# Moving the layer-norm statistics of two sub-chunks from a chunk's start into the projection stream before it

### What is the reference?

```python
xn = _layernorm(x)                       # x: (8, 2048, 4096) f32
s = attention(xn, Wq, Wk, Wv, Wo)        # 32 query heads, 8 key/value heads of 128, RoPE, causal
g = silu(lora_moe(xn, A, B, Wr))         # 4 experts of rank 16, top 2
return x + s * g

def _layernorm(x, axis=-1, eps=1e-5):
    m = jnp.mean(x, axis=axis, keepdims=True)
    v = jnp.var(x, axis=axis, keepdims=True)
    return (x - m) / jnp.sqrt(v + eps)
```

### What does the change do?

The two functions for the transfer and for the statistics are lifted out of the chunk loop. The sums and the spread scale now share one PSUM tile (`prp`) per slot where they had two (`sx`, `rbp`). For the second chunk, the transfers of sub-chunks 0 and 1 are issued behind blocks 38 and 41 of the first chunk, and their statistics behind blocks 42 and 45, in two PSUM tiles of their own (`pre_ps`). The second chunk then skips the statistics of these two and only normalises them.

```diff
--- before.py
+++ after.py
@@ -261,63 +261,65 @@
         b_lgb = _Buf("lgb"); b_lgnat = _Buf("lg_nat"); b_gtsc = _Buf("gt_sc")
         b_gtbfn = _Buf("gt_bfn"); b_gatesT = _Buf("gatesT"); b_g4 = _Buf("g4_bf")
 
+        NS = NHB * SUB
+
+        def rec_xch(sub, c0):
+            sl_ = sub % 2
+            t0c = c0 + sub * SUB
+            in_ap = bass.AP(xT, t0c, [[S, 128], [128 * S, NHB], [1, SUB]])
+            sch.dma("gd", f"xch{sl_}",
+                    lambda g, o=xsq[sl_][:, 0:NS], i=in_ap: g.dma_start(o, i),
+                    reads=[dbuf["xT"]], writes=[b_xa[sl_]])
+
+        def rec_stats(sub, c0, prp_t, b_prp_t):
+            sl = sub % 2
+            sch.op("sc", lambda s, o=xsq[sl][:, NS:2 * NS], i=xsq[sl][:, 0:NS]:
+                   s.activation(o, i, AF.Square),
+                   reads=[b_xa[sl]], writes=[b_xs[sl]])
+            for hb in range(NHB):
+                rhs = bass.AP(xsq[sl], hb * SUB, [[2 * NS, 128], [NS, 2], [1, SUB]])
+                sch.op("pe", lambda t, o=prp_t[0:1, 0:2 * SUB], l=ones_col, r=rhs,
+                       st=(hb == 0), sp=(hb == NHB - 1):
+                       t.matmul(o, l, r, start=st, stop=sp),
+                       reads=[b_const, b_xa[sl], b_xs[sl]], writes=[b_prp_t])
+            stp, b_stp = stat[sl], b_stat[sl]
+            sbp, b_sbp = statb[sl], b_statb[sl]
+            m = stp[0:1, 0:SUB]; ex2 = stp[0:1, SUB:2 * SUB]
+            var = stp[0:1, 2 * SUB:3 * SUB]; lnv = stp[0:1, 5 * SUB:6 * SUB]
+            sch.op("ve", lambda v, o=stp[0:1, 0:2 * SUB], i=prp_t[0:1, 0:2 * SUB]:
+                   v.tensor_scalar(o, i, INVH_c, None, ALU.mult),
+                   reads=[b_prp_t, b_cf], writes=[b_stp])
+            sch.op("ve", lambda v, o=var, a=m, bb=m:
+                   v.tensor_tensor(o, a, bb, ALU.mult), reads=[b_stp], writes=[b_stp])
+            sch.op("ve", lambda v, o=var, a=ex2, bb=var:
+                   v.tensor_tensor(o, a, bb, ALU.subtract), reads=[b_stp], writes=[b_stp])
+            sch.op("sc", lambda s, o=lnv, i=var: s.activation(o, i, AF.Ln, bias=EPS_c),
+                   reads=[b_stp, b_cf], writes=[b_stp])
+            sch.op("sc", lambda s, o=sbp[0:1, 0:SUB], i=lnv:
+                   s.activation(o, i, AF.Exp, scale=NHALF_c),
+                   reads=[b_stp, b_cf], writes=[b_sbp])
+            sch.op("ve", lambda v, o=sbp[0:1, SUB:2 * SUB], i0=m, i1=sbp[0:1, 0:SUB]:
+                   v.scalar_tensor_tensor(o, i0, NEG1_c, i1, ALU.mult, ALU.mult),
+                   reads=[b_stp, b_sbp, b_cf], writes=[b_sbp])
+            sch.op("pe", lambda t, o=prp_t[:], l=ones_row, r=sbp[0:1, 0:2 * SUB]:
+                   t.matmul(o, l, r, start=True, stop=True),
+                   reads=[b_const, b_sbp], writes=[b_prp_t])
+            sch.op("sc", lambda s, o=rbnb[sl][:], i=prp_t[:]: s.copy(o, i),
+                   reads=[b_prp_t], writes=[b_rbnb[sl]])
+
         for c in range(NCH):
             c0 = c * CH
 
             with ExitStack() as pa:
-                sx = [pa.enter_context(nc.psum_tensor(f"sx{c}_{i}", [1, 2 * SUB], F32)) for i in range(2)]
-                rbp = [pa.enter_context(nc.psum_tensor(f"rbp{c}_{i}", [128, 2 * SUB], F32)) for i in range(2)]
-                b_sx = [sch.new_psum_buf(f"sx{i}") for i in range(2)]
-                b_rbp = [sch.new_psum_buf(f"rbp{i}") for i in range(2)]
-
-                NS = NHB * SUB
-
-                def rec_xch(sub):
-                    sl_ = sub % 2
-                    t0c = c0 + sub * SUB
-                    in_ap = bass.AP(xT, t0c, [[S, 128], [128 * S, NHB], [1, SUB]])
-                    sch.dma("gd", f"xch{sl_}",
-                            lambda g, o=xsq[sl_][:, 0:NS], i=in_ap: g.dma_start(o, i),
-                            reads=[dbuf["xT"]], writes=[b_xa[sl_]])
+                prp = [pa.enter_context(nc.psum_tensor(f"prp{c}_{i}", [128, 2 * SUB], F32)) for i in range(2)]
+                b_prp = [sch.new_psum_buf(f"prp{i}") for i in range(2)]
 
                 if c == 0:
-                    rec_xch(0); rec_xch(1)
+                    rec_xch(0, c0); rec_xch(1, c0)
                 for sub in range(NSUB):
                     sl = sub % 2
-                    sch.op("sc", lambda s, o=xsq[sl][:, NS:2 * NS], i=xsq[sl][:, 0:NS]:
-                           s.activation(o, i, AF.Square),
-                           reads=[b_xa[sl]], writes=[b_xs[sl]])
-                    sxp, b_sxp = sx[sl], b_sx[sl]
-                    for hb in range(NHB):
-                        rhs = bass.AP(xsq[sl], hb * SUB, [[2 * NS, 128], [NS, 2], [1, SUB]])
-                        sch.op("pe", lambda t, o=sxp[0:1, 0:2 * SUB], l=ones_col, r=rhs,
-                               st=(hb == 0), sp=(hb == NHB - 1):
-                               t.matmul(o, l, r, start=st, stop=sp),
-                               reads=[b_const, b_xa[sl], b_xs[sl]], writes=[b_sxp])
-                    stp, b_stp = stat[sl], b_stat[sl]
-                    sbp, b_sbp = statb[sl], b_statb[sl]
-                    m = stp[0:1, 0:SUB]; ex2 = stp[0:1, SUB:2 * SUB]
-                    var = stp[0:1, 2 * SUB:3 * SUB]; lnv = stp[0:1, 5 * SUB:6 * SUB]
-                    sch.op("ve", lambda v, o=stp[0:1, 0:2 * SUB], i=sxp[0:1, 0:2 * SUB]:
-                           v.tensor_scalar(o, i, INVH_c, None, ALU.mult),
-                           reads=[b_sxp, b_cf], writes=[b_stp])
-                    sch.op("ve", lambda v, o=var, a=m, bb=m:
-                           v.tensor_tensor(o, a, bb, ALU.mult), reads=[b_stp], writes=[b_stp])
-                    sch.op("ve", lambda v, o=var, a=ex2, bb=var:
-                           v.tensor_tensor(o, a, bb, ALU.subtract), reads=[b_stp], writes=[b_stp])
-                    sch.op("sc", lambda s, o=lnv, i=var: s.activation(o, i, AF.Ln, bias=EPS_c),
-                           reads=[b_stp, b_cf], writes=[b_stp])
-                    sch.op("sc", lambda s, o=sbp[0:1, 0:SUB], i=lnv:
-                           s.activation(o, i, AF.Exp, scale=NHALF_c),
-                           reads=[b_stp, b_cf], writes=[b_sbp])
-                    sch.op("ve", lambda v, o=sbp[0:1, SUB:2 * SUB], i0=m, i1=sbp[0:1, 0:SUB]:
-                           v.scalar_tensor_tensor(o, i0, NEG1_c, i1, ALU.mult, ALU.mult),
-                           reads=[b_stp, b_sbp, b_cf], writes=[b_sbp])
-                    sch.op("pe", lambda t, o=rbp[sl][:], l=ones_row, r=sbp[0:1, 0:2 * SUB]:
-                           t.matmul(o, l, r, start=True, stop=True),
-                           reads=[b_const, b_sbp], writes=[b_rbp[sl]])
-                    sch.op("sc", lambda s, o=rbnb[sl][:], i=rbp[sl][:]: s.copy(o, i),
-                           reads=[b_rbp[sl]], writes=[b_rbnb[sl]])
+                    if not (c == 1 and sub < 2):
+                        rec_stats(sub, c0, prp[sl], b_prp[sl])
                     rb_bc = bass.AP(rbnb[sl], 0, [[2 * SUB, 128], [0, 4], [1, SUB]])
                     nb_bc = bass.AP(rbnb[sl], SUB, [[2 * SUB, 128], [0, 4], [1, SUB]])
                     for hb in range(0, NHB, 4):
@@ -331,8 +333,8 @@
                                v.tensor_tensor(o, a, bb, ALU.add),
                                reads=[b_xs[sl], b_rbnb[sl]], writes=[b_xnT])
                     if sub + 2 < NSUB:
-                        rec_xch(sub + 2)
-                sch.fence_psum(b_sx[0], b_sx[1], b_rbp[0], b_rbp[1])
+                        rec_xch(sub + 2, c0)
+                sch.fence_psum(b_prp[0], b_prp[1])
                 if debug:
                     for hb in range(NHB):
                         dap = bass.AP(xnT_dump, hb * 128 * S + c0, [[S, 128], [1, CH]])
@@ -494,6 +496,9 @@
                 rot_ps = pqk.enter_context(nc.psum_tensor(f"rotp{c}", [128, CH], F32))
                 b_sqp = [sch.new_psum_buf(f"sqp{i}") for i in range(2)]
                 b_rotp = sch.new_psum_buf("rotp")
+                if c == 0:
+                    pre_ps = [pqk.enter_context(nc.psum_tensor(f"pre{i}", [128, 2 * SUB], F32)) for i in range(2)]
+                    b_pre = [sch.new_psum_buf(f"pre{i}") for i in range(2)]
                 pend_rot = []
                 for obi in range(8, len(ob_order)):
                     ob = ob_order[obi]; sl = obi % 3
@@ -543,17 +548,14 @@
                     pend_rot.append(rot_chain)
                     if obi + 3 < len(ob_order):
                         rec_wdma(obi + 3)
-                    if c == 0 and obi in (41, 44):
-                        subn = (obi - 41) // 3
-                        sln = subn % 2
-                        t0c = CH + subn * SUB
-                        in_ap = bass.AP(xT, t0c, [[S, 128], [128 * S, NHB], [1, SUB]])
-                        sch.dma("gd", f"xch{sln}",
-                                lambda g, o=xsq[sln][:, 0:NS], i=in_ap: g.dma_start(o, i),
-                                reads=[dbuf["xT"]], writes=[b_xa[sln]])
+                    if c == 0 and obi in (38, 41):
+                        rec_xch((obi - 38) // 3, CH)
```

(5 more changed lines are left out.)

### Where does the old version spend its time?

One profiled execution on the slowest core, in us unless ns is written; L12 is line 12 of the kernel. 1 busy time (PEld: TensorE's weight loads), 2 busy tenths in 40 slices (PEclk: granted clock), 3 DMA queues, 4 the chain that ended last, 5 costly groups with the idle time before them and its releaser, 6 DMA issues.

```text
span 4061.9 us, 40268 instructions; the slowest of 8 cores (4030.8 to 4061.9 us)
## 1 busy us (share of the span) xinstructions
PE 3513.0 (86%) x15180; PEld 1341.2 (33%) x15180; DVE 746.6 (18%) x1462; ACT 1199.2 (30%) x1448; POOL 84.6 (2%) x145
## 2 busy tenths in 40 slices
PE   2688999994789999996787787878888999999998
PEld 0233444441334444441121121211112444444443
DVE  2201111113201111111222222222221111111111
ACT  2101111113001111115676676767775000000000
POOL 1000000000000000000000000000000000000000
PEclk8789999997899999997888888988889999999999
DMA  7432545475232555532000000010000444444442
GB/s 86 72 65 45 95 92 91 91 122 68 51 65 50 93 94 94 94 66 62 24 14 25 24 14 24 10 29 22 15 15 30 105 113 111 107 112 107 114 104 78
DMA packets 130397, 273.32 MB, mean 67 GB/s; under 512 B 40672, under 2 KB 89952, under 8 KB 109536
## 3 DMA queue, kind: packets, MB, share of 16 engines
q0 software_dynamic: 51984, 153.28, 25.5%
q1 hardware_dynamic: 78224, 117.47, 8.1%
HBM read 365.27 MB, written 58.72 MB: 104 GB/s over the span
## 4 chain that ended last, share of the span: by engine, by line
PE 82%; ACT 7%; DVE 4%; DMA 3%; issue 3%; DVEq 0%; SPq 0%; ACTq 0%; POOL 0%; POOLq 0%
PE sqp L507 27%; PE stp L779 22%; PE denrb L705 8%; PE otp L696 8%; PE svp L368 6%; PE ptp L650 5%; ACT pt L666 4%; DMA xsq<-xT 2%; PE sx L295 1%; DMA qt<-QTs 1%; DVE rb_sb L727 1%; ACT xsq L288 1%; PE dlp L786 1%; PE rotp L517 1%; PE lgp L404 1%
## 5 line engine op out<-in xcount | busy, mean ns | idle before, releaser
L507 PE MATMUL sqp<-xnT,wg 128*128 128x512 bf16 x5120 | 1117.8, 379 | 3.3 <-DVE mid_sb L487 3.3
L779 PE MATMUL stp<-OTr,wo 128*128 128x512 bf16 x4096 | 897.6, 380 | 2.1 <-DVE OTr L731 2.1
L507 PEld LDWEIGHTS sqp<-xnT,wg 128*128 128x128 bf16 x5120 | 500.9, 98 | 607.8 <-issue 4.2
L779 PEld LDWEIGHTS stp<-OTr,wo 128*128 128x128 bf16 x4096 | 396.1, 98 | 499.3 <-issue 32.5
L650 PE MATMUL ptp<-qt,ktg 128*128 128x512 bf16 (+3 forms) x1280 | 360.6, 389 | 111.7 <-DMA qt<-QTs 67.4
L696 PE MATMUL otp<-pt,vg 128*128 128x512 bf16 (+3 forms) x1280 | 371.1, 374 | 94.0 <-DVE pt L681 71.2
L666 ACT ACTIVATE pt<-ptp,cf_sb 128x1024 bf16<-128x1024 f32 x384 | 431.4, 1185 | 5.0 <-PE denrb L705 3.1
L510 ACT CAST qraw<-sqp 128x1024 bf16<-128x1024 f32 x80 | 81.0, 1012 | 1022.6 <-PE sqp L507 1010.0
L705 PE MATMUL denrb<-pt,const_sb 128*1 128x512 bf16 (+3 forms) x1280 | 362.0, 367 | 0.0
L673 ACT ACTIVATE pt<-ptp,cf_sb 128x512 bf16<-128x512 f32 (+3 forms) x512 | 301.2, 612 | 101.0 <-PE ptp L650 64.3
L790 ACT ACTIVATE gt<-dlp 128x1024 bf16<-128x1024 f32 x64 | 65.6, 1025 | 844.8 <-PE dlp L786 844.8
(11 more groups left out here) (70 smaller groups left out, 1120.0 us busy)
## 6 DMA issues: line engine op xcount, KB each, us to landing
wg<-Wblk POOLq DMA_DIRECT2D x96, 1024.0 KB, 10.0
wo<-Wo_blk POOLq DMA_DIRECT2D x32, 1024.0 KB, 12.5
xt<-xT SPq DMA_DIRECT2D x32, 1024.0 KB, 11.4
outT<-outst SPq DMA_DIRECT2D x64, 512.0 KB, 3.6
xsq<-xT POOLq DMA_DIRECT2D x8, 2048.0 KB, 25.7
QTs<-qsp SPq DMA_DIRECT2D x64, 256.0 KB, 6.7
qt<-QTs SPq DMA_DIRECT2D x128, 128.0 KB, 2.3
Vs<-vstag SPq DMA_DIRECT2D x16, 256.0 KB, 5.5
```

Of the source, the lines that this page charges most:

```text
L507: t.matmul(o, l, r, start=st, stop=sp),
L779: t.matmul(o, l, r, start=st, stop=sp),
```

### How fast was the old version?

| what | value |
|---|---|
| time, median of 2 runs | 4058.84 us (4058.47 to 4059.22) |
| the profiled execution's own time | 4063.49 us |
| its span, slowest of 8 cores | 4061.9 us (others from 4030.8) |
| PE busy | 3513.0 us, 86% of the span |
| ACT busy | 1199.2 us, 30% |
| DVE busy | 746.6 us, 18% |
| chain that ended last: PE sqp L507 (K and Q blocks) | 27% of the span |
| PE sx L295 (ones matmuls), in all | 74.6 us busy, 130.7 us idle before, for ACT xsq L288 |
| mean granted TensorE clock, core 0 | 0.928 |

### What was expected?

It took TensorE in the projection stream and a serial chain at the seam between the chunks to bound the kernel. Terms: 44 + 2 - 23, about 23 us more, so 4081 us, range 4068 to 4093 us.

### Did it help?

Slower: a run takes 0.58% more time than it did.

| what | before | after |
|---|---|---|
| time, median | 4057.1 us (15 runs) | 4085.0 us (16 runs) |
| ratio of the times | 1 | 1.0058 (95% interval 1.0044 to 1.0072) |
| profiled execution, slowest span | 4061.9 us | 4081.0 us |
| mean of the eight spans | 4045.7 us | 4073.4 us |

The kernel became 0.58% slower, which is 23.5 us of 4057.1 us (18 to 29 us by the interval).

The account below looks back on a forecast made before the run.

Parts of the forecast that it names:

- two exposed passes: Projection stream, behind blocks 42 and 45: statistics passes not hidden, about 22 us each, 44 us added before the clock's 2 us.
- The mechanism: Projection stream: TensorE takes its instructions in order, so the next block waits for the whole statistics pass, about 22 us.
- The gap's size: Behind block 42, wait of the next block: 2.0 + 7.0 + 0.3 + 8.6 + 4.2, about 22 us, twice.
- The clock's term: Block behind a moved pass: a clock still low after the pause may add 2 us per pause; 2 us in the sum.
- The seam's gain: Seam between the chunks: second transfer issued near 959 instead of 984.78, 25.7 us earlier, leaving a gain of about 23 us.
- The loss: At the seam: third statistics pass keeps ScalarE and TensorE until about 988, a little past the transfer's landing at 984.5.
- Both terms: Stream and seam: 46 us added by the passes and the low clock, against about 23 us gained at the seam.
- The other side: Projection stream: not slower, near 4058 us, if passes ran under neighbouring blocks, adding only 17 us of ones matmuls against 23 us.

### Why was the prediction right?

**What was forecast.** 4081 us, 23 us slower, and no change beyond 2%: two exposed passes in the projection stream would cost more (46 us) than the seam between the chunks gives back (23 us). Measured was a ratio of 1.0058 (1.0044 to 1.0072), which is 23.5 us of 4057.1 us. The mechanism was right; that the number came this close is partly luck, as the terms below show.

**The main cause.** A statistics pass is a relay between ScalarE, TensorE and VectorE: Square, 32 ones matmuls, a small chain, a broadcast matmul. It was put whole between two projection blocks. TensorE takes its matmuls in order, so it stood first behind Square (8.88 us idle) and then behind the small chain (3.81 us idle), with the next block ready all the while. The first pass stretched the step from block to block from 14.25 to 36.86 us and the second to 37.26 us. With the same passes cut in three and spread over successive blocks, the steps were 21.25 us at most, and the kernel took 0.9978 (0.9967 to 0.9989) of the time before instead of 1.0058. In the stream the same passes cost 14.5 us instead of 50.4. Of the 36 us between, 25.7 are TensorE's idle time in the two passes (8.88 and 3.81 us, then 9.16 and 3.80), and 9.7 are the lower clock behind the pauses (4.9 in the ones matmuls, 4.8 in the blocks that follow). The waits, not the work, made the change a loss. The Trainium skill, "TensorE: Matmul & The Clock Gate", section "The mechanism", says that matmuls start and end strictly in program order. The trace agrees: the next block's first matmul is at 880.69, behind the broadcast matmul at 880.18.

**The gap's size.** The prediction added 2.0 us of casts, 7.0 of Square, 0.3 between, 8.6 of ones matmuls and 4.2 of small chain and broadcast, about 22 us per pass. The steps show 22.6 and 23.0 us above the usual. The ones matmuls took 9.35 us in the first pass, since the first of them ran at the lower clock.

**The clock's term was too small.** The prediction put 2 us into the sum for a clock still low after a pause, and counted one pause. Both blocks behind a pass were slow, 16.19 and 16.26 us against 13.81, so the term is 4.8 us. With that and the gaps, the stream lost 50.4 us where 46 had been forecast. The windows of the first pass, with the granted clock in the column PEclk:

```profile
...
core 1: us, PE busy (x) PEld busy (x) DVE busy (x) ACT busy (x) POOL busy (x), PEclk, DMA share, GB/s
858.30:867.00 8.70, 0.00 (x0) 0.01 (x1) 1.99 (x3) 8.47 (x3) 0.54 (x1) 0.68 1.25 156
867.00:871.60 4.60, 4.58 (x11) 1.38 (x12) 0.00 (x0) 0.00 (x0) 0.00 (x0) 0.50 1.20 227
871.60:876.40 4.80, 4.77 (x22) 1.69 (x20) 0.00 (x0) 0.00 (x0) 0.00 (x0) 0.99 0.49 103
876.40:880.70 4.30, 0.52 (x2) 0.12 (x2) 2.04 (x4) 1.01 (x2) 0.00 (x0) 0.74 0.00 0
880.70:885.30 4.60, 4.60 (x12) 1.59 (x12) 0.00 (x0) 0.59 (x1) 0.00 (x0) 0.50 0.02 4
885.30:896.90 11.60, 11.60 (x55) 5.29 (x54) 0.00 (x0) 0.00 (x0) 0.00 (x0) 1.00 0.00 0
896.90:911.00 14.10, 14.10 (x67) 6.37 (x65) 1.99 (x3) 1.93 (x2) 0.53 (x1) 1.00 0.50 94
...
```

After 8.7 us in which TensorE had no matmul the first 4.60 us of ones matmuls run at 0.50, which is 1.2 GHz. After a stretch of 4.3 us with 0.52 us of TensorE work it is 0.50 again for 4.60 us of the next block, then 1.00, which is 2.4 GHz. The Trainium skill, "TensorE: Matmul & The Clock Gate", section "What's actually happening", says that the array's default is the half rate, and that being busy brings the full one. The trace agrees, with 0.50 behind both pauses; with the passes cut in three there was no pause, and the clock was 1.00 throughout the moved passes.

**The seam's gain.** The prediction had the second of the two transfers at the seam issued 25.7 us earlier, with part of it lost because the statistics pass of the third sub-chunk holds ScalarE until about 75.3 us behind the start of the last block (988 in its own times), past the landing at 984.5. By these times 25.7 - 3.5 = 22.2 us are left, which it calls about 23. The loss came as said: on the core that ended last the Square of the fourth sub-chunk follows the third pass and not its transfer, and starts 76.9 us behind the last block. From the start of the last block to the first V block it became 22.1 us shorter on the slowest cores, but 18.9 us on the mean of all eight (128.99 to 110.14 us). The prediction had read the seam from one core, and it was the one with the longest (132.62 us, the others from 123.43). With both passes left out altogether, the two sub-chunks normalised with stale factors, the kernel took 0.9943 (0.9921 to 0.9966) of the time before, 23 us less. So the gain is real and nothing later takes it back.

**Why the terms make more than the time.** Both terms missed to the same side: the stream lost 50.4 us and not 46, and the seam gave 22.1 us on the slowest cores or 18.9 on the mean, and not 23. They make 28.3 or 31.5 us, where the sum had been 23 and the time rose by 23.5 us. The interval of the time reaches from 18 to 29 us, so part of the difference can be noise. Part lies in stages that the change does not touch: from the first attention matmul to the first one of the output projection the cores were between 14.7 us faster and 10.0 us slower than before, 3.0 us faster on the mean, and the mean of the eight spans rose by 27.7 us. What moved them is open. So the closeness of 4081 us to the measured time is luck to the extent of these 5 to 8 us; direction and mechanism are not.

**The other side.** The prediction named the way to a time that is not slower: passes that run under the neighbouring blocks, so that only their 17 us of ones matmuls are added. By its terms, 17 - 23 us, that is 4053 us and not the 4058 it names. With each pass cut in three behind successive blocks it came so, and the kernel gained, at 0.9978 of the time before: its ones matmuls took 14.0 us, for at the full clock a pass needs 7.00 us and not the 8.64 us read at the seam.

**Not foreseen.** Half of the price bought nothing that stands out. With only the first pass moved the stream lost 25.0 us, and the seam had already become 21.3 us shorter on the mean of the eight cores; with the second the stream lost as much again, and the seam was 18.9 us shorter. This is read from the chains of waits; the time of that version, 1.0024 (0.9994 to 1.0054) of the time before, is too wide to show it.

### What carries over to other kernels?

Work that passes from engine to engine should not be put whole into the instruction stream of an engine that is the bottleneck: each handover makes that engine wait until the others are done, here 12.7 us in the first pass. Cut it at the handovers and put each part one block of the main work behind the part it needs; then only the busy time of the parts on that engine is paid, here 7.0 us in place of 25. Before more of it is moved, look for what bounds the place it comes from after the first move: here the next pass in the row set the end, however early the transfer was issued. And read a stage from all cores before its gain is put into a sum: here one stage took between 123.4 and 132.6 us on the eight cores of one execution.

### What did the runs show of the hardware that had not been expected?

A pause of 3.81 us between two stretches of matmuls was followed by the lower clock: the projection block behind it ran at 0.50 for its first 4.60 us and took 16.19 us against 13.81. So each pass paid for the clock twice, in its own ones matmuls (9.35 us in the first pass against 7.00 us without pauses) and in the block that followed.
